# Causal attention on one core: score tiles over all 128 partition rows instead of 32-row groups

## The chip, the core and the metric

The kernel runs as one program on one core of a Trainium2 chip. Its time is device time in microseconds, from the first to the last instruction and what lies around them. Three runs of the kernel before gave 3054.45, 3061.22 and 3059.09 us, a median of 3059.09 us.

## What is computed

Four images of 64 x 64 pixels with 128 channels pass through four layers. Only layer 0 is touched by the change. After two 3 x 3 convolutions and a gate (c3) it runs causal attention over the N = 4096 pixels of an image, with queries and keys of 4 numbers and values of 16:

```python
q = f @ Wq + bq
k = f @ Wk + bk
v = f @ Wv + bv
scale = jnp.float32(np.sqrt(C // 8))
dot = jnp.einsum('bnd,bmd->bnm', q, k) / scale
mask = jnp.tril(jnp.ones((N, N), jnp.float32), -1)
dot = dot - (1.0 - mask) * 10000000000.0
dot = dot - jnp.max(dot, axis=-1, keepdims=True)
e = jnp.exp(dot) * mask
probs = e / (jnp.sum(e, axis=-1, keepdims=True) + 1e-10)
atten = jnp.einsum('bnm,bmd->bnd', probs, v)
```

Layers 1 to 3 (two self-attentions over half-resolution pixels, and a gated layer with a layer norm between them) follow and are the same in both kernels.

## The kernel before

**Tiling of layer 0.** The 4 x 4096 pixels are cut into 32 chunks of 512, eight to an image; `lc(g)` is a chunk's place in its image, 0 to 7. A chunk's queries look at the keys of the chunks 0 to `lc(g)` of its image, and the work is cut into pairs of score tiles: `pairs(g)` = 2 (lc + 1), so 72 pairs to an image and 288 in all. A pair is two matmuls that fill two PSUM banks.

**Each score is computed twice.** `score_pair` (line 476) makes scores with queries on the PSUM partitions; VectorE takes their row maximum in `max_pair` (line 1002). One chunk later, `exp_pair` on TensorE (line 522) makes them with keys on the partitions and the maximum already taken off, ScalarE's `exp_pair` (line 804) puts the exponential into `prob`, and `attend` (line 534) multiplies `prob` by the values in eight matmuls, each of which writes 32 PSUM partitions.

**The operands.** `qop` and `kop` have 128 partitions in four groups of 32 (`G32`). All four groups hold the same 18 rows: two for the maximum, in a high and a low part, and sixteen that give the product of queries and keys from high and low parts. So one group alone gives a whole score. The score pair uses groups 0 and 1, one for each of its two matmuls, and the exponent pair groups 2 and 3. A matmul with 32 rows occupies 32 of TensorE's 128 rows.

**The order on TensorE is written out by hand.** The loop runs over steps s = 0 to 34 and, in each, over 27 places u. Step s makes the second convolution of chunk s (places 0 to 17) and the first convolution of chunk s + 3 (places 18 to 26), one tap of three full-array matmuls (lines 383 to 385, 128 x 128 weights, 512 columns) at each place. Between the taps, from place 4 on, stand the score pairs of chunk `cm` = s - 1 and the exponent pairs of chunk `ce` = s - 2, the same pair number i of both side by side: `score_free`, `exp_free` (waits, and mask matmuls in bf16 for tiles on the diagonal), the score pair, the exponent pair, and at each odd i from 3 an `attend`. A step closes with `project_values` (line 448), which waits until all maxima of the step have been taken. Steps 29 to 31 have no first convolution, and steps 32 to 34 no convolution at all.

**The waits.** `score_free` lets pair i start when VectorE has reduced pair i - 1 (`s_drained`), `exp_free` when ScalarE has done exponent pair i - 1 (`exp_done`). Both stand ahead of the score pair on TensorE's queue, so what follows them waits too. The last matmul of a pair tells VectorE (`s_filled`) or ScalarE (`t_filled`).

**The blocks that result.** Where chunk `cm` is at place c of 1 to 7, 2c pairs are shared and two are score pairs alone; where it opens an image, two are shared and the 14 others are exponent pairs of the image before. Over four images that is 230 blocks of four matmuls, 58 of a score pair alone and 58 of an exponent pair alone. Of the 112 `attend` calls inside the steps, 84 follow a block of four and 28 an exponent pair alone.

Of the kernel before, what the change touches and what calls it, by code (L numbers as in the profile page):

```python
# [8 lines left out]
ALU = mybir.AluOpType  # L9
# [5 lines left out]
P = 128  # L15
# [18 lines left out]
G32 = 32  # L34
# [7 lines left out]
def chunk_ok(g):  # L42

    return 0 <= g < NG


def lc(g):

    return g % CHUNKS
# [7 lines left out]
def pairs_before(g):  # L57

    return sum(pairs(i) for i in range(max(0, g)))
# [7 lines left out]
def max_bank(g, i):  # L67

    return 0 if g == NG - 1 and i % 2 else 3


def exp_bank(g, i):

    return 3 if g == NG - 1 and i % 2 else 5
# [56 lines left out]
def build_program(nc, x, W1, b1, W2, b2, Wq, bq, Wk, bk, Wv, bv, W3, b3, gamma1,  # L131
# [3 lines left out]
    with ctx:  # L135
# [3 lines left out]
        def sem(name):  # L139
            return ctx.enter_context(nc.semaphore(name))  # L140
# [9 lines left out]
        B1, B2A, B2B, QB, KB, BL, BG, BR, BO, G1, G3, BE, MQ, MQB, MK, MKB = range(NB)  # L150
# [4 lines left out]
        with ExitStack() as one:  # L155
            def sa(name, shape, dt=F32):
                return one.enter_context(nc.sbuf_tensor(name, shape, dt))
# [22 lines left out]
            kop = sa("kop", [P, KSLOTS, CHUNK], F32R)  # L180
            qop = sa("qop", [P, 3, CHUNK], F32R)
# [7 lines left out]
            mneg = sa("mneg", [P, 2, TILES])  # L189
# [24 lines left out]
        psum = ctx.enter_context(nc.psum_tensor("psum", [P, 8, CHUNK], F32))  # L214
# [36 lines left out]
        S = {n: sem(n) for n in names_a + names_b}  # L251
# [23 lines left out]
        def kslot(g):  # L275
            return g % KSLOTS
# [101 lines left out]
        def _(pe):  # L378
            mm, tr = nc.tensor.matmul, nc.tensor.transpose
# [86 lines left out]
            def score_pair(g, i):  # L466

                tp, kc = divmod(i, lc(g) + 1)
                key = g - lc(g) + kc
                bank = max_bank(g, i)  # L470
                diag = kc == lc(g)
                width = 2 * (tp + 1) * P if diag else CHUNK
                for a in range(2):
                    t = 2 * tp + a
                    rows_ = slice(a * G32, (a + 1) * G32)
                    last = mm(psum[:, bank + a, 0:width], qop[rows_, g % 3, t * P:(t + 1) * P], kop[rows_, kslot(key), 0:width],  # L476
                              start=not diag, stop=True, skip_group_check=diag)
                last.then_inc(S["s_filled"], 1)

# [36 lines left out]
            def exp_pair(g, i):  # L516

                kc, t0 = i // 2, 2 * (i % 2)
                key = g - lc(g) + kc
                for a in range(2):  # L520
                    rows_ = slice((2 + a) * G32, (3 + a) * G32)
                    last = mm(psum[:, exp_bank(g, i) + a, :], kop[rows_, kslot(key), (t0 + a) * P:(t0 + a + 1) * P], qop[rows_, g % 3, :],  # L522
                              start=kc != lc(g), stop=True)
                last.then_inc(S["t_filled"], 1)

# [42 lines left out]
            for s in range(NG + 3):  # L568
                cm, ce, cy = s - 1, s - 2, s - 3
                for u in range(STEPS):  # L570
                    if u == 1 and chunk_ok(cy):
                        attend(cy, lc(cy))
                    if u == 2 and chunk_ok(ce):
                        max_rows(ce)
                    if u == 3 and s + 5 < NG:
                        transpose_x(s + 5)
                    if u == 4 and chunk_ok(cm):
                        transpose_c3(cm)
                    if u == 12 and chunk_ok(cy) and s < NG:
                        attention_out(cy)  # L580
                    if s < NG:
                        if u < 2 * TAPS:
                            conv2_tap(s, u % TAPS, u < TAPS)
                        elif s + 3 < NG:
                            conv1_tap(s + 3, u - 2 * TAPS)
                    for i in share(units(s), u, 4):
                        score, exps = chunk_ok(cm) and i < pairs(cm), chunk_ok(ce) and i < pairs(ce)
                        if score:
                            score_free(cm, i)
                        if exps:  # L590
                            exp_free(ce, i)
                        if score:
                            score_pair(cm, i)
                        if exps:
                            exp_pair(ce, i)
                        if exps and i >= 3 and i % 2 == 1:
                            attend(ce, (i - 3) // 2)
                    if u == 23 and s < NG:
                        project(s)
# [127 lines left out]
            for b in range(B):  # L727
# [14 lines left out]
                for s in range(GROUPS + 3):  # L742
# [19 lines left out]
                    if 0 <= f < GROUPS:  # L762
# [4 lines left out]
                        for h in range(H2G):  # L767
                            last = tr(psum[:, 5, h * P:(h + 1) * P], oT[:, f % 2, h * P:(h + 1) * P], ident[:])
# [190 lines left out]
        def _(dve):  # L959
            tt, ts, stt = nc.vector.tensor_tensor, nc.vector.tensor_scalar, nc.vector.scalar_tensor_tensor  # L960
# [52 lines left out]
            dve.wait_ge(w_loaded, W_LOADS)  # L1013
            dve.wait_ge(pool_set, POOL_SET)

            for w_, col, k in ((0, QB, 0.25), (1, KB, 1.0)):
                wide = sq[:, w_, :].rearrange("p (g c) -> p g c", c=G32)[:, :, 2:18].rearrange("p g (i d) -> p g i d", d=DQK)
                for i in range(4):
                    ts(wide[:, :, i, :], wqk[:, w_].unsqueeze(1).to_broadcast([P, 4, DQK]), k, None, ALU.mult).then_inc(dve_set, 1)
                sel = rowsel[:, :, 2:18].rearrange("p g (i d) -> p g i d", d=DQK)  # L1020
                for g in range(4):
                    tt(seltmp[:, 4 * g:4 * g + 4, :], sel[:, g], bqk[:, w_].unsqueeze(1).to_broadcast([P, 4, DQK]), ALU.mult).then_inc(dve_set, 1)
                dve.wait_ge(dve_set, 10 + 10 * w_)
                red(bias[:, col:col + 1], seltmp[:, :, :].rearrange("p a d -> p (a d)"), AX.X, ALU.add).then_inc(dve_set, 1)
                dve.wait_ge(dve_set, 11 + 10 * w_)
                ts(bias[:, col:col + 1], bias[:, col:col + 1], k, None, ALU.mult).then_inc(dve_set, 1)
# [23 lines left out]
            for s in range(NG + 3):  # L1050
# [50 lines left out]
                if chunk_ok(cm):  # L1101
                    dve.wait_ge(S["s_drained"], pairs_before(cm + 1))
                    red(mneg[:, 0, :], mpart[:, :, 0:lc(cm) + 1], AX.X, ALU.max).then_inc(S["max_step"], 1)
                    dve.wait_ge(S["max_step"], 3 * cm + 1)

                    ts(mneg[:, 1, :], mneg[:, 0, :], -1.0, 1e9, ALU.mult, ALU.min).then_inc(S["max_step"], 1)
                    dve.wait_ge(S["max_step"], 3 * cm + 2)
                    nc.vector.tensor_copy(mnegh[:], mneg[:, 1, :]).then_inc(S["max_step"], 1)
                    dve.wait_ge(S["max_step"], 3 * cm + 3)
                    ms_ = mstat[:, :, :].rearrange("p t (g c) -> p t g c", c=G32)  # L1110
                    mh_ = mnegh[:].bitcast(F32)
                    nc.vector.tensor_copy(ms_[:, :, :, 0], mh_.unsqueeze(2).to_broadcast([P, TILES, 4]))
                    tt(ms_[:, :, :, 1], mneg[:, 1, :].unsqueeze(2).to_broadcast([P, TILES, 4]), mh_.unsqueeze(2).to_broadcast([P, TILES, 4]),
                       ALU.subtract).then_inc(S["m_ready"], 1)
# [324 lines left out]
```

## Time and profile before

| what | before |
| --- | --- |
| median of three runs | 3059.09 us |
| the profiled execution | 3053.26 us |
| its span, first to last instruction | 3051.4 us |
| TensorE (PE) matmuls, busy | 2738.0 us, 90% of the span |
| TensorE weight loads (PEld), busy | 1934.4 us |
| VectorE (DVE), busy | 1353.4 us |
| ScalarE (ACT), busy | 1249.4 us |
| mean granted TensorE clock | 0.939 of 2.4 GHz |

How to read it: matmuls are pipelined, so the busy time of one counts from its start to the end of its way through the array, and those of neighbours overlap. What a matmul costs is the distance between its start and the start of the next one. Weight loads are listed as an engine of their own, PEld, and may lie under the matmul before. Layer 0 runs from the start to about 1355 us, the rest behind it.

### The profile page before, as it was taken

How to read it: one execution, taken by the hardware profiler on the slowest of the kernel's cores; microseconds unless marked ns; L12 is line 12 of the kernel's file. 1: busy time of each engine (PE TensorE's matmuls, PEld its weight loads, DVE VectorE, ACT ScalarE, POOL GpSimd, SP SyncE). 2: the span in 40 equal slices, each digit the busy share in tenths (PEclk: the TensorE clock that was granted, in tenths of full speed). 3: DMA queues.
4: the chain of work that ended last, by engine and by line, in shares of the span. 5: the costliest groups of instructions: out<-in, count | busy, mean ns of one | idle time of the engine just before them, and what ended most of it. 6: DMA issues, size and time to landing. Idle time of an engine off the chain costs nothing.

```text
span 3051.4 us, 33798 instructions
## 1 busy us (share of the span) xinstructions
PE 2738.0 (90%) x13160; PEld 1934.4 (63%) x13192; DVE 1353.4 (44%) x2139; ACT 1249.4 (41%) x2030; POOL 524.8 (17%) x564
## 2 busy tenths in 40 slices
PE   7999999999999999779969989869899789898698
PEld 6655556555655465337747867757677568677577
DVE  3345524553455344533483342563433733335733
ACT  2233333343333423345434444444444444444443
POOL 2100001000100000001061111151111521111611
PEclk9999999999999999969989999979999899999799
DMA  3000000000000000200000010000100000000001
GB/s 83 18 21 21 11 21 21 21 21 21 21 21 8 15 14 15 66 11 1 1 1 1 15 42 1 0 1 1 51 6 1 1 0 15 15 1 1 1 1 28
DMA packets 91004, 46.72 MB, mean 15 GB/s; under 512 B 5088, under 2 KB 90848, under 8 KB 90848
## 3 DMA queue, kind: packets, MB, share of 16 engines
q1 hardware_dynamic: 90848, 44.56, 5.3%
q8 instruction: 107, 1.75, 0.2%
q14 instruction: 49, 0.40, 0.0%
HBM read 27.78 MB, written 16.78 MB: 15 GB/s over the span
## 4 chain that ended last, share of the span: by engine, by line
PE 78%; DVE 11%; ACT 4%; issue 3%; POOL 3%; DMA 0%; DVEq 0%; SPq 0%; ACTq 0%; POOLq 0%
PE psum L383 21%; PE psum L384 19%; PE psum L385 19%; PE psum L534 5%; PE psum L476 4%; DVE mpart L1002 3%; PE psum L699 2%; PE psum L448 1%; DVE pg L1162 1%; PE psum L522 1%; DVE xn L1128 1%; PE psum L514 1%; ACT pg L905 1%; PE psum L390 1%; ACT prob L804 1%
## 5 line engine op out<-in xcount | busy, mean ns | idle before, releaser
L1162 DVE TENSOR_TENSOR pg<-res,pg 128x1024 fp32r<-128x1024 f32 x256 | 313.6, 1225 | 838.9 <-ACT pg L905 838.9
L1002 DVE TENSOR_REDUCE mpart<-psum 128x2 f32<-128x1024 f32 (+1 forms) x288 | 335.9, 1167 | 445.0 <-PE psum L476 445.0
L804 ACT ACTIVATE prob<-psum 128x1024 f32<-128x1024 f32 x288 | 293.9, 1024 | 438.9 <-PE psum L522 438.9
L905 ACT ACTIVATE pg<-res 128x1024 fp32r<-128x1024 f32 x256 | 271.5, 1060 | 383.9 <-PE psum L385 382.7
L383 PE MATMUL psum<-pg,t_planes 128*128 128x512 f32 x1024 | 414.4, 405 | 10.4 <-issue 10.4
L384 PE MATMUL psum<-pg,t_planes 128*128 128x512 f32 x1024 | 407.4, 398 | 0.0
L385 PE MATMUL psum<-pg,t_planes 128*128 128x512 f32 x1024 | 407.4, 398 | 0.0
L383 PE MATMUL psum<-xn_planes 128*128 128x512 f32 x640 | 264.7, 414 | 74.5 <-POOL xn_planes L1333 46.0
L896 ACT ACTIVATE res<-psum 128x1024 f32<-128x1024 f32 x192 | 196.6, 1024 | 231.1 <-PE psum L385 231.1
L383 PE MATMUL psum<-planes,w2h 128*128 128x512 f32 x576 | 270.9, 470 | 4.5 <-DVE planes L979 4.5
L1345 POOL COPY kept<-res 128x512 f32<-128x512 f32 x192 | 118.2, 635 | 819.2 <-ACT res L896 819.2
L384 PE MATMUL psum<-xn_planes 128*128 128x512 f32 x640 | 256.4, 401 | 0.0
L385 PE MATMUL psum<-xn_planes 128*128 128x512 f32 x640 | 255.7, 400 | 0.0
L384 PE MATMUL psum<-planes,w2h 128*128 128x512 f32 x576 | 238.3, 414 | 0.0
L385 PE MATMUL psum<-planes,w2l 128*128 128x512 f32 x576 | 237.9, 413 | 0.0
L383 PEld LDWEIGHTS psum<-pg,t_planes 128*128 128x128 f32 x1024 | 194.3, 190 | 55.3 <-issue 13.5
L385 PEld LDWEIGHTS psum<-pg,t_planes 128*128 128x128 f32 x1024 | 193.8, 189 | 46.9
L384 PEld LDWEIGHTS psum<-pg,t_planes 128*128 128x128 f32 x1024 | 194.0, 189 | 41.9
L383 PEld LDWEIGHTS psum<-xn_planes 128*128 128x128 f32 x640 | 124.0, 194 | 107.4 <-issue 61.3
L383 PEld LDWEIGHTS psum<-planes,w2h 128*128 128x128 f32 x576 | 113.2, 197 | 116.4 <-issue 103.6
L534 PE MATMUL psum<-prob,vaug 128*32 128x512 f32 x1152 | 177.2, 691 | 0.0
L476 PE MATMUL psum<-kop,qop 32*128 32x512 f32 (+1 forms) x576 | 143.4, 493 | 17.7 <-ACT prob L804 10.0
(220 smaller groups left out, 4236.8 us busy)
## 6 DMA issues: line engine op xcount, KB each, us to landing
xin<-in_x SPq DMA_DIRECT2D x32, 256.0 KB, 3.2
obuf<-in_x SPq DMA_DIRECT2D x32, 256.0 KB, 2.8
after_layer<-obuf SPq DMA_DIRECT2D x32, 256.0 KB, 2.2
xt_a<-after_layer SPq DMA_DIRECT2D x4, 1024.0 KB, 8.0
xt_b<-after_layer SPq DMA_DIRECT2D x4, 1024.0 KB, 10.1
out_x<-xt_a SPq DMA_DIRECT2D x16, 256.0 KB, 2.9
out_x<-xt_b SPq DMA_DIRECT2D x16, 256.0 KB, 2.9
prob<-in_L_conv_W SPq DMA_DIRECT2D x1, 1152.0 KB, 8.4
```

What stands on the lines that cost most here:

```text
L383: mm(o, wh, xh, start=start, stop=False)
L384: mm(o, wh, xl, start=False, stop=False)
L385: return mm(o, wl, xh, start=False, stop=stop)
L476: last = mm(psum[:, bank + a, 0:width], qop[rows_, g % 3, t * P:(t + 1) * P], kop[rows_, kslot(key), 0:width], start=not diag, stop=True, ...
L534: last = mm(psum[q * G32:(q + 1) * G32, bP, :], vaug[:, (key % VSLOTS) * TILES + q, :], prob[:, (e + q // 2) % 4, q % 2, :], start=n == 0, ...
L699: last = tr(psum[:, pair + q, t * P:(t + 1) * P], store[KEPT[Q, J]][t][:, (j % TILES) * P:(j % TILES + 1) * P], ident[:])
L804: a(prob[:, e % 4], psum[:, exp_bank(g, i):exp_bank(g, i) + 2, :], ACT.Exp).then_inc(S["exp_done"], 1)
L896: a(pexp[:, j % 2], psum[:, pair:pair + 2, :], ACT.Copy if mirrored[0] else ACT.Exp, accum_out=zsum[:, ih, j:j + 1]).then_inc(S["p_ready"], 1)
L905: a(Ph[:, j % 2], pexp[:, j % 2], ACT.Copy).then_inc(S["ph_ready"], 1)
L1002: red(mpart[:, 2 * tp:2 * tp + 2, kc], psum[:, bank:bank + 2, 0:width], AX.X, ALU.max).then_inc(S["s_drained"], 1)
L1162: tt(Pl[:, j % 2], pexp[:, j % 2], Ph[:, j % 2].bitcast(F32), ALU.subtract).then_inc(S["pl_ready"], 1)
L1345: nc.gpsimd.tensor_copy(store[KEPT[j // TILES, 2 * ih + q]][j % TILES], pexp[:, j % 2, q * CHUNK:(q + 1) * CHUNK]).then_inc(S["kept_done"], 1)
```

## The change

Both matmuls of a score pair and both of an exponent pair take all 128 partitions of `qop` and `kop` in place of one group of 32. The four groups hold the same rows, so each matmul now adds up four copies of the score. To make up for it the query weights and bias are scaled by 0.25 / 4 in place of 0.25, and the negative maximum that is added to `qop` by a quarter as well. The number of instructions on each engine, their order, their waits and the PSUM banks are the same; the diff is all of it.

```diff
@@ score_pair, on TensorE
                 for a in range(2):
                     t = 2 * tp + a
-                    rows_ = slice(a * G32, (a + 1) * G32)
-                    last = mm(psum[:, bank + a, 0:width], qop[rows_, g % 3, t * P:(t + 1) * P], kop[rows_, kslot(key), 0:width],
+                    last = mm(psum[:, bank + a, 0:width], qop[:, g % 3, t * P:(t + 1) * P], kop[:, kslot(key), 0:width],
                               start=not diag, stop=True, skip_group_check=diag)
@@ exp_pair, on TensorE
                 for a in range(2):
-                    rows_ = slice((2 + a) * G32, (3 + a) * G32)
-                    last = mm(psum[:, exp_bank(g, i) + a, :], kop[rows_, kslot(key), (t0 + a) * P:(t0 + a + 1) * P], qop[rows_, g % 3, :],
+                    last = mm(psum[:, exp_bank(g, i) + a, :], kop[:, kslot(key), (t0 + a) * P:(t0 + a + 1) * P], qop[:, g % 3, :],
                               start=kc != lc(g), stop=True)
@@ on VectorE
-            for w_, col, k in ((0, QB, 0.25), (1, KB, 1.0)):
+            for w_, col, k in ((0, QB, 0.25 / 4), (1, KB, 1.0)):
...
-                    ts(mneg[:, 1, :], mneg[:, 0, :], -1.0, 1e9, ALU.mult, ALU.min).then_inc(S["max_step"], 1)
+                    ts(mneg[:, 1, :], mneg[:, 0, :], -0.25, 0.25e9, ALU.mult, ALU.min).then_inc(S["max_step"], 1)
```

## Rows read from the trace of the kernel before

**Rows 1.** The page, part 4: the last chain's time by line, share of span.

```profile
PE psum L383 21%; PE psum L384 19%; PE psum L385 19%; PE psum L534 5%; PE psum L476 4%; DVE mpart L1002 3%; PE psum L699 2%; PE psum L448 1%; DVE pg L1162 1%; PE psum L522 1%; DVE xn L1128 1%; PE psum L514 1%; ACT pg L905 1%; PE psum L390 1%; ACT prob L804 1%
```

**Rows 2.** Groups by line, TensorE, 60 to 1355 us: busy, mean ns, idle before, releasers.

```profile
L522 PE MATMUL psum<-qop,kop 32*128 32x512 f32 x576 | 148.2, 512 | 4.2 <-ACT prob L804 3.3 <-DVE qop L1057 0.8
L476 PE MATMUL psum<-kop,qop 32*128 32x512 f32 (+1 forms) x576 | 143.4, 493 | 17.7 <-ACT prob L804 10.0 <-DVE mpart L1002 7.4 <-issue 0.2
...
L514 PE MATMUL psum<-mask_k,identb 128*128 128x512 bf16 x96 | 31.8, 385 | 11.5 <-DVE mpart L1002 7.4 <-ACT prob L804 1.9 <-issue 0.5
...
L500 PE MATMUL psum<-mask_q,identb 128*128 128x256 bf16 (+1 forms) x128 | 21.9, 253 | 9.0 <-DVE mpart L1002 9.0
```

**Rows 3.** Timeline, PE, a block of four without attend: start us, us, engine, line.

```profile
617.60 0.41 PE L385 MATMUL psum<-planes,w2l 128*128 128x512 f32 x1
617.94 0.50 PE L476 MATMUL psum<-kop,qop 32*128 32x512 f32 x2
617.94 0.50 PE L522 MATMUL psum<-qop,kop 32*128 32x512 f32 x2
618.37 0.50 PE L383 MATMUL psum<-planes,w2h 128*128 128x512 f32 x1
618.71 0.41 PE L384 MATMUL psum<-planes,w2h 128*128 128x512 f32 x1
```

**Rows 4.** Timeline, PE, a block of four with attend behind it.

```profile
613.04 0.40 PE L385 MATMUL psum<-planes,w2l 128*128 128x512 f32 x1
613.37 0.50 PE L476 MATMUL psum<-kop,qop 32*128 32x512 f32 x2
...
613.81 1.06 PE L534 MATMUL psum<-prob,vaug 128*32 128x512 f32 x8
```

**Rows 5.** Timeline, PE, first and last of eleven full-array matmuls in a row.

```profile
637.06 0.39 PE L384 MATMUL psum<-c3l,sqh 128*128 128x512 f32 x1
...
639.42 0.41 PE L385 MATMUL psum<-planes,w1l 128*128 128x512 f32 x1
```

**Rows 6.** Timeline, PE, attend directly behind a full-array matmul.

```profile
122.56 0.41 PE L385 MATMUL psum<-planes,w2l 128*128 128x512 f32 x1
122.90 1.07 PE L534 MATMUL psum<-prob,vaug 128*32 128x512 f32 x8
```

**Rows 7.** Timeline, all engines, behind the block of rows 3; brackets: idle, releaser.

```profile
618.48 1.23 DVE L1002 TENSOR_REDUCE mpart<-psum 128x2 f32<-128x1024 f32 x1 [3.34 <-PE psum L476]
618.52 1.02 ACT L804 ACTIVATE prob<-psum 128x1024 f32<-128x1024 f32 x1 [2.97 <-PE psum L522]
...
619.76 0.50 PE L476 MATMUL psum<-kop,qop 32*128 32x512 f32 x2 [0.40 <-DVE mpart L1002]
```

**Rows 8.** Timeline, all engines, the last score pair of a step.

```profile
641.85 0.51 PE L476 MATMUL psum<-kop,qop 32*128 32x512 f32 x2
642.39 1.23 DVE L1002 TENSOR_REDUCE mpart<-psum 128x2 f32<-128x1024 f32 x1 [0.87 <-PE psum L476]
...
643.67 1.91 PE L448 MATMUL psum<-wv,c 128*128 128x32 f32 x8 [1.32 <-DVE mpart L1002]
```

**Rows 9.** Timeline, PE, two of the 128 x 130 matmuls of attention_out.

```profile
616.06 0.28 PE L550 MATMUL psum<-mxh,atth 128*128 128x130 f32 x1
616.17 0.27 PE L551 MATMUL psum<-mxh,attl 128*128 128x130 f32 x1
```

**Rows 10.** The end of layer 0, by stretches: us, busy of PE, PEld, DVE, ACT, POOL; granted clock, DMA.

```profile
1283.00:1355.00 72.00, 54.88 (x293) 20.24 (x294) 31.06 (x49) 33.46 (x38) 0.00 (x0) 0.72 0.06 14
```

**Rows 11.** Timeline, all engines, two blocks of step 32, which has no convolution.

```profile
1313.04 0.79 PE L476 MATMUL psum<-kop,qop 32*128 32x512 f32 x2
...
1313.92 1.02 ACT L804 ACTIVATE prob<-psum 128x1024 f32<-128x1024 f32 x1 [1.58 <-PE psum L522]
1315.09 0.79 PE L476 MATMUL psum<-kop,qop 32*128 32x512 f32 x2 [1.25 <-ACT prob L804]
```

**Rows 12.** Timeline, PEld, a weight load inside the stream of rows 5.

```profile
637.07 0.19 PEld L385 LDWEIGHTS psum<-c3h,sql 128*128 128x128 f32 x1
```

## The prediction, as put on record before the run

> **What bounds the kernel now.** I read the chain of waits first, by line. Its three largest lines are the full-array matmuls of the helper `three`, and the score and attention matmuls stand there too, at 4%, 5% and 1% [rows 1]: TensorE sets the pace, so what counts is when one of its matmuls can start after another. Then I read the groups of layer 0. The exponent matmuls, the score matmuls and the two kinds of mask were held up for 4.2 + 17.7 + 11.5 + 9.0 = 42.4 us in all [rows 2], small beside a stretch of about 1300 us. Most blocks therefore find their data ready, and work added to TensorE's queue lengthens the step.
>
> The timeline then gives prices. In a block of four, the score pair and the exponent pair start together, and the next convolution matmul follows after 0.43 us [rows 3]. Four row groups do run at once. But the block waits 0.33 us behind the last full-array matmul, and the first matmul behind it takes 0.34 us until its successor starts. In a plain stream, eleven starts lie 639.42 - 637.06 = 2.36 us apart, 0.236 us each [rows 5], so changing the way the array is divided costs about 0.10 us on either side of the block. The other engines come later: VectorE and ScalarE begin 0.54 and 0.58 us after the block's start [rows 7].
>
> **The change part by part.** It takes away no instruction and no wait; it alters how far apart starts lie. A full-array matmul is taken at 0.236 us, also where it has 512 new columns and other weights each time. The stream of rows 5 is just that, with a weight load of 0.19 us [rows 12] under the matmul before.
>
> *Block of four, no attend (230 - 84 = 146).* From the last convolution matmul ahead to the second one behind it is 618.71 - 617.60 = 1.11 us now [rows 3]. Then it is six steps of 0.236, 1.42 us. That is +0.31 us each, 45.3 us.
>
> *Block of four, attend behind (84).* From the matmul ahead to attend is 613.81 - 613.04 = 0.77 us now [rows 4]. Then four steps of 0.236 lead to the last exponent matmul, and attend, which divides the array by columns, starts 0.34 us behind that, as behind any full-array matmul [rows 6]: 1.28 us. The change of division is paid by attend in either kernel. +0.51 us each, 42.8 us.
>
> *Pairs alone.* Two matmuls in row groups cost what four do. 30 exponent pairs without attend and 30 score pairs inside a step go from 1.11 to four steps of 0.236, 0.94 us: -0.17 us each, -10.2 us. 28 exponent pairs with attend go from 0.77 to 0.47 + 0.34 = 0.81 us: +1.1 us.
>
> *End of a step (28 of the score pairs alone).* `project_values` waits for the last maximum: 643.67 - 641.85 = 1.82 us [rows 8], of which 0.54 lie ahead of the reduction. With the second score matmul starting 0.24 us after the first and lasting 0.40, as in the stream [rows 5], plus the 0.04 us from end to reduction, that is 0.68: +0.14 us each, 3.9 us.
>
> *Narrow tiles.* 64 score matmuls on the diagonal have 256 columns. Their price lies between 0.11 us, that of 130 columns [rows 9], and 0.236; I take 0.13, nearer the first, because half the columns of 0.236 is 0.12. -6.8 us against the sums above, and 0 at the other end.
>
> *Blocks bound by their round trip.* Where one tap alone lies between two blocks, the second waited for VectorE: 619.76 - 617.94 = 1.82 us from start to start [rows 7]. Some 20 slots look like that. Then TensorE's own work takes 7 x 0.236 = 1.65 us, but ScalarE is later: the fourth matmul starts at 0.71, ends at 1.11, ScalarE starts 0.08 behind it, takes 1.02, and TensorE goes on 0.05 later: 2.26 us. So the wait for VectorE becomes one for ScalarE, and the slot grows by 0.44 in place of 0.31: +2.6 us. Where two taps lie between, TensorE needs 10 x 0.236 = 2.36 us and nobody waits.
>
> *Steps without convolution.* At the end of layer 0 the mean granted clock is 0.72 [rows 10], so part of it runs at 1.2 GHz. There two blocks without attend are 1315.09 - 1313.04 = 2.05 us apart, and it is ScalarE that TensorE waits for [rows 11]. At 1.2 GHz a step is at most 2 x 0.236 = 0.47 us, so the fourth matmul starts 1.4 us late. With its 0.8 us, ScalarE's 1.02 and 0.2 of handing over the round is at most 3.4 us; at 2.4 GHz it is 2.26. So each of the 14 blocks of step 32 costs between 0.2 and 1.4 us where 0.31 or 0.51 is in the sums: -2 to +14 us. I take +4, because the busier TensorE may also keep the higher level in part.
>
> *VectorE's scalings.* Another constant in the same instructions: nothing.
>
> Sum: 45.3 + 42.8 - 10.2 + 1.1 + 3.9 - 6.8 + 2.6 + 4 = 82.7 us, all in layer 0. The profiled execution took 3053.26 us, span 3051.4, and gives 3136. It lies 5.8 us below the median of 3059.09, so on the median's scale the forecast is 3059 + 83 = 3142 us, 2.7% slower.
>
> The Trainium skill weighs in for the kernel before, more than the rows do. Its page "TensorE: Matmul & The Clock Gate", Part 3, "Measured speedup vs the span model", has four matmuls of 32 rows and 512 columns run 3.07 times as fast together as one by one. By it the four would take 3.07 x 0.43 = 1.32 us in place of 4 x 0.236 = 0.94, an estimate, and 230 blocks would cost about 87 us more. The rows show 0.94 / 0.43 = 2.2 times, without the price of entering and leaving.
>
> **The rivals.**
>
> *A, weight loads in the open: larger.* If the weights of a block came in only after the matmul ahead had run, each start would lie later by what a matmul shows with its weights exposed, 0.50 in place of 0.40 us [rows 3, 5]. 230 x 4 x 0.10 = 92 us more: 3059 + 83 + 92 = 3234. Against it: the stream of rows 5 hides every load. What speaks for it is that a block's waits stand directly ahead of its matmuls. Chance 0.04.
>
> *B, the round trip through ScalarE decides: larger.* The exponent pair is full 0.6 us later than now. If ScalarE's other work falls into that gap, blocks without attend pay the 0.44 of the round and not 0.31, 146 x 0.13 = 19 us, and step 32 stays at the lower clock, 10 us. 3059 + 83 + 29 = 3171. For it: ScalarE already ended some waits [rows 2]. Against: with two taps between, TensorE's own 2.36 us is over the 2.26. Chance 0.20.
>
> *C, the waits soak it up: smaller.* If the 42.4 us of waits in front of the blocks [rows 2] all vanish under the longer queue, 3059 + 83 - 42 = 3100. For it: VectorE's data would be there when TensorE comes. Against: a block whose wait is for the pair just ahead moves along with it. Chance 0.14.
>
> *D, matmuls into four different banks overlap more closely: faster.* The stream of rows 5 adds up into one bank for long stretches, a block fills four. Let x be the distance of its matmuls. A block of four without attend then costs 0.47 + 4x against 1.11, one with attend 0.236 + 4x + 0.10 against 0.77, a pair alone the same with 2x. Over the 146, 84, 60 and 28 of them that is 1096 x less 180 us, and 4 us more for the step ends: it turns faster below x = 0.16. At the 0.11 of the 130-column matmuls [rows 9], the closest starts of full-array matmuls that I found, it is 56 us less: 3003. Against it: 512 columns have lain at 0.236 us with weights changing each time. Chance 0.03.
>
> The skill names such a spacing: the same page, "Back-to-back issue gap", states about 131 ns for each matmul of 512 columns in a sustained stream of weight loads and matmuls, at which D would be, as an estimate, 33 us faster, 3026. The 0.236 us of rows 5 disagrees with it.
>
> **How the numbers follow.** The forecast, +83 us, has chance 0.57, with 3125 to 3160 of its own (the narrow tiles at either price and step 32 at either end are 20 us). A 0.04, B 0.20, C 0.14, D 0.03, and 0.02 that gains and losses cancel. The range takes in C and B and leaves out A, D and the cancelling: 3100 to 3176. What a measurement of this kernel tells from no change is about 0.2%, 6 us. Faster by more than that: D, 0.03; within it 0.02; slower 0.95.
>
> **What would show it.** Right: score and exponent matmuls 0.23 to 0.25 us apart, the first of them 0.24 behind the convolution and the convolution 0.24 behind the last, attend 0.34 behind it; VectorE starts 0.68 us after a block's first matmul and ScalarE 1.2. The stretch of layer 0 is about 83 us longer, the rest unchanged. Wrong: starts 0.33 us apart (A); TensorE's idle time for ScalarE in many slots with two taps (B); the 42.4 us nearly gone (C); starts under 0.16 us apart (D). A change behind layer 0, which runs the same instructions, would be none of these.

## The result, and the profile after

The changed kernel takes 3126.28 us (median of four runs, 3120.31 to 3135.43), the kernel before, run beside it, 3056.77. The ratio is 1.023, 95% interval 1.0214 to 1.0247: slower, by 65 to 75 us. The forecast was +83 us, with 3100 to 3176 as its range.

The page of the changed kernel, parts 1 and 4 (busy time of each engine, and the last chain by line):

```profile
PE 2810.3 (90%) x13192; PEld 2079.0 (66%) x13192; DVE 1349.1 (43%) x2139; ACT 1251.5 (40%) x2030; POOL 525.2 (17%) x564
...
PE psum L383 19%; PE psum L384 18%; PE psum L385 18%; PE psum L532 5%; PE psum L475 4%; PE psum L520 4%; PE psum L697 2%; DVE mpart L1000 2%; ACT prob L802 2%; PE psum L448 1%; PE psum L513 1%; DVE pg L1160 1%; DVE xn L1126 1%; ACT pg L903 1%; PE psum L390 1%
```

The change removes two lines, so score matmuls are now L475, exponent matmuls L520 (1% of the chain before, 4% now, against [rows 1]). VectorE and ScalarE are as busy as before. The profiled execution took 3128.3 us, span 3126.5, 75.1 more than before. Layer 0 (its last attend) ends at 1428.3 us in place of 1353.5, 74.8 later: nearly all of it is there.

The timeline of TensorE shows a block of four with attend, one without, and a score pair alone; a row with x2 is a pair whose second matmul starts about 0.23 us after the first:

```profile
641.49 0.40 PE L385 MATMUL psum<-planes,w2l 128*128 128x512 f32 x1
641.73 0.63 PE L475 MATMUL psum<-kop,qop 128*128 128x512 f32 x2
642.20 0.63 PE L520 MATMUL psum<-qop,kop 128*128 128x512 f32 x2
642.76 1.06 PE L532 MATMUL psum<-prob,vaug 128*32 128x512 f32 x8
...
646.50 0.40 PE L385 MATMUL psum<-planes,w2l 128*128 128x512 f32 x1
646.74 0.63 PE L475 MATMUL psum<-kop,qop 128*128 128x512 f32 x2
647.21 0.63 PE L520 MATMUL psum<-qop,kop 128*128 128x512 f32 x2
647.67 0.40 PE L383 MATMUL psum<-planes,w2h 128*128 128x512 f32 x1
647.91 0.41 PE L384 MATMUL psum<-planes,w2h 128*128 128x512 f32 x1
...
671.64 0.41 PE L385 MATMUL psum<-planes,w1l 128*128 128x512 f32 x1
671.88 0.63 PE L475 MATMUL psum<-kop,qop 128*128 128x512 f32 x2
672.35 0.40 PE L383 MATMUL psum<-planes,w1h 128*128 128x512 f32 x1
672.58 0.40 PE L384 MATMUL psum<-planes,w1h 128*128 128x512 f32 x1
```

From 646.50 to 647.91 are 1.41 us, against 1.11 in [rows 3], and from 641.49 to attend 1.27, against 0.77 in [rows 4]. Over all blocks between convolutions at the full clock, without waits or masks, the medians are 1.41 and 1.26; pairs alone take 0.94 (671.64 to 672.58) in place of 1.11. The first score matmul follows the convolution after 0.24 us, the convolution follows the last exponent matmul after 0.23: the 0.10 us that each side of a block cost before are gone.

The waits in front of the blocks, by group, TensorE, 60 to 1430 us:

```profile
L475 PE MATMUL psum<-kop,qop 128*128 128x512 f32 (+1 forms) x576 | 191.6, 414 | 19.1 <-ACT prob L802 18.9 <-issue 0.2
L520 PE MATMUL psum<-qop,kop 128*128 128x512 f32 x576 | 183.2, 401 | 4.0 <-ACT prob L802 3.3 <-DVE qop L1055 0.8
...
L513 PE MATMUL psum<-mask_k,identb 128*128 128x512 bf16 x128 | 38.6, 383 | 8.4 <-ACT prob L802 8.1 <-DVE mpart L1000 0.3
...
L499 PE MATMUL psum<-mask_q,identb 128*128 128x256 bf16 (+1 forms) x128 | 21.7, 251 | 9.8 <-DVE mpart L1000 9.5
```

They add up to 41.3 us against 42.4 in [rows 2], but the releaser is another: in front of the score matmuls it was VectorE for 7.4 us and ScalarE for 10.0, now ScalarE for 18.9. The timeline of all engines shows why:

```profile
1322.48 0.63 PE L475 MATMUL psum<-kop,qop 128*128 128x512 f32 x2
...
1323.15 1.23 DVE L1000 TENSOR_REDUCE mpart<-psum 128x2 f32<-128x1024 f32 x1 [1.15 <-PE psum L475]
...
1323.61 1.02 ACT L802 ACTIVATE prob<-psum 128x1024 f32<-128x1024 f32 x1 [1.35 <-PE psum L520]
...
1324.78 0.70 PE L475 MATMUL psum<-kop,qop 128*128 128x512 f32 x2 [0.50 <-ACT prob L802]
```

VectorE starts 0.67 us behind the block's start, ScalarE 1.13; the round closes after 2.30 us, through ScalarE. In [rows 7] it closed after 1.82, through VectorE.

### The profile page after: what moved, and what is told of

Read it like the earlier page. It is cut to its first block, busy times and chain, and to the rows that moved or that the text cites. A ratio compares the mean times of both kernels' runs of the same rounds, so it can differ in the third digit from the quotient of the medians.

```text
span 3126.5 us, 33830 instructions
## 1 busy us (share of the span) xinstructions
PE 2810.3 (90%) x13192; PEld 2079.0 (66%) x13192; DVE 1349.1 (43%) x2139; ACT 1251.5 (40%) x2030; POOL 525.2 (17%) x564
## 4 chain that ended last, share of the span: by engine, by line
PE 79%; DVE 9%; ACT 5%; POOL 4%; issue 3%; DMA 0%; DVEq 0%; SPq 0%; ACTq 0%; POOLq 0%
PE psum L383 19%; PE psum L384 18%; PE psum L385 18%; PE psum L532 5%; PE psum L475 4%; PE psum L520 4%; PE psum L697 2%; DVE mpart L1000 2%; ACT prob L802 2%; PE psum L448 1%; PE psum L513 1%; DVE pg L1160 1%; DVE xn L1126 1%; ACT pg L903 1%; PE psum L390 1%
## 5 line engine op out<-in xcount | busy, mean ns | idle before, releaser
L383 PE MATMUL psum<-planes,w2h 128*128 128x512 f32 x576 | 258.2, 448 | 4.4 <-DVE planes L977 4.4
L384 PE MATMUL psum<-planes,w2h 128*128 128x512 f32 x576 | 237.4, 412 | 0.0
L384 PEld LDWEIGHTS psum<-pg,t_planes 128*128 128x128 f32 x1024 | 193.0, 188 | 41.3
L475 PE MATMUL psum<-kop,qop 128*128 128x512 f32 (+1 forms) x576 | 191.6, 414 | 19.1 <-ACT prob L802 18.9
L520 PE MATMUL psum<-qop,kop 128*128 128x512 f32 x576 | 183.2, 401 | 4.0 <-ACT prob L802 3.3
```

Of the source, the lines that this page charges most:

```text
L383: mm(o, wh, xh, start=start, stop=False)
L384: mm(o, wh, xl, start=False, stop=False)
L475: last = mm(psum[:, bank + a, 0:width], qop[:, g % 3, t * P:(t + 1) * P], kop[:, kslot(key), 0:width], start=not diag, stop=True, skip_gro ...
L520: last = mm(psum[:, exp_bank(g, i) + a, :], kop[:, kslot(key), (t0 + a) * P:(t0 + a + 1) * P], qop[:, g % 3, :], start=kc != lc(g), stop=True)
```

## The experiments

The theory under test: a block costs 0.236 us for each matmul that shares rows with the one before, and about 0.10 us whenever the array's division changes. Its first rival is that only the number of full-array matmuls counts; a second question, which the result raised, is where the 8 us between the forecast's sum and the trace went.

**Half of the change: the scores alone.** In this and the following diffs `...` marks what is left out.

```diff
-                    last = mm(..., qop[rows_, g % 3, t * P:(t + 1) * P], kop[rows_, kslot(key), 0:width],
+                    last = mm(..., qop[:, g % 3, t * P:(t + 1) * P], kop[:, kslot(key), 0:width],
...
-                    ts(mneg[:, 1, :], mneg[:, 0, :], -1.0, 1e9, ALU.mult, ALU.min)
+                    ts(mneg[:, 1, :], mneg[:, 0, :], -0.25, 1e9, ALU.mult, ALU.min)
```

> Half of the change: the score pair takes all 128 rows, the exponent pair stays in two row groups. The queries keep their scale, and the row maximum, now of four copies, is scaled by a quarter, so the output is the same. Theory (each change of the array's division costs about 0.10 us on top of 0.236 us for each full-array matmul): a block of four goes from 1.11 to 0.236 + 0.236 + 0.33 + 0.43 + 0.34 = 1.57 us, one with attend from 0.77 to 1.23, so +106 us for 230 blocks, -5 for 30 pairs alone, +4 at the step ends, -7 for narrow tiles: +98 us against the kernel before, or about +90 if the half-rate clock shrinks as it did with the whole change; in any case slower than the whole change (+75). Rival (only the number of matmuls over all rows counts): half of the whole change, +37 us.

Measured: 3137.34 us, ratio 1.0267 (1.0243 to 1.0291), +80 us. TensorE's timeline, a block with attend:

```profile
611.65 0.40 PE L385 MATMUL psum<-planes,w1l 128*128 128x512 f32 x1
611.89 0.62 PE L475 MATMUL psum<-kop,qop 128*128 128x512 f32 x2
612.45 0.50 PE L521 MATMUL psum<-qop,kop 32*128 32x512 f32 x2
612.88 1.06 PE L533 MATMUL psum<-prob,vaug 128*32 128x512 f32 x8
```

The exponent pair starts 0.56 us after the scores (0.23 + 0.33), and attend comes 1.23 us behind the convolution, as priced. Half of the change costs more than the whole: the rival's +37 is out. The block prices hold (1.57 and 1.22 us in the median), the time falls short of their +98, as with the whole change.

**The other half: the exponents alone.**

```diff
-                    last = mm(..., kop[rows_, kslot(key), (t0 + a) * P:(t0 + a + 1) * P], qop[rows_, g % 3, :],
+                    last = mm(..., kop[:, kslot(key), (t0 + a) * P:(t0 + a + 1) * P], qop[:, g % 3, :],
...
-            a(prob[:, e % 4], psum[:, exp_bank(g, i):exp_bank(g, i) + 2, :], ACT.Exp)
+            a(prob[:, e % 4], psum[:, exp_bank(g, i):exp_bank(g, i) + 2, :], ACT.Exp, scale=0.25)
```

> The other half of the change: the exponent pair takes all 128 rows, the score pair stays in two row groups; the exponential's input is scaled by a quarter, so the output is the same. Theory (change of division costs): a block of four goes from 1.11 to 0.33 + 0.43 + 0.236 + 0.236 + 0.236 = 1.47 us, one with attend from 0.77 to 0.33 + 0.43 + 0.236 + 0.34 = 1.34: +53 and +48 us, -5 + 1 for exponent pairs alone: +97 us, or about +90 with less half-rate clock; slower than the whole change. Rival (only the number of matmuls over all rows counts): +37 us.

Measured: 3183.8 us, ratio 1.0403 (1.0377 to 1.043), +123 to 127 us, more than expected.

```profile
616.97 0.39 PE L385 MATMUL psum<-planes,w2l 128*128 128x512 f32 x1
617.29 0.50 PE L476 MATMUL psum<-kop,qop 32*128 32x512 f32 x2
617.72 0.73 PE L521 MATMUL psum<-qop,kop 128*128 128x512 f32 x2
618.29 0.40 PE L383 MATMUL psum<-planes,w2h 128*128 128x512 f32 x1
```

The first exponent matmul starts 0.43 us behind the scores, but the convolution follows it only after 0.57 us and not after 0.47: the first matmul in a new division holds its successor up by 0.10, and the expectation had left that out. With it a block takes 1.57 us (+0.46) and one with attend 1.42 (+0.65): 67 + 55 - 4 = 118 us; the starts at the blocks add up to 125 us more in the trace. The rival is out here too.

**Row groups of 64.**

```diff
-                    rows_ = slice(a * G32, (a + 1) * G32)
+                    rows_ = slice(a * 2 * G32, (a + 1) * 2 * G32)
...
-                    rows_ = slice((2 + a) * G32, (3 + a) * G32)
+                    rows_ = slice(a * 2 * G32, (a + 1) * 2 * G32)
```

The query scale and the factor of the negative maximum, which this diff leaves out, are halved to match.

> Row groups of 64: the two matmuls of a score pair take rows 0 to 63 and 64 to 127, and so do the two of an exponent pair; scales are halved to match, the output is the same. Theory (matmuls in different rows start together, those in the same rows 0.236 us apart, changing the division costs 0.10 us on either side): a block of four goes from 1.11 to 0.33 + 0.236 + 0.43 + 0.34 = 1.34 us, one with attend from 0.77 to 1.00: +0.23 us for 230 blocks, +53 us against the kernel before, between it and the whole change. Rival (halves do not run together): four starts 0.236 apart and both changes of division, 1.75 us: +140 us.

Measured: 3074.74 us, ratio 1.0068 (1.0045 to 1.0091), +18 us by the medians, +21 by the ratio.

```profile
616.72 0.40 PE L385 MATMUL psum<-planes,w2l 128*128 128x512 f32 x1
617.05 0.50 PE L476 MATMUL psum<-kop,qop 64*128 64x512 f32 x2
617.39 0.40 PE L522 MATMUL psum<-qop,kop 64*128 64x512 f32 x2
617.72 0.51 PE L383 MATMUL psum<-planes,w2h 128*128 128x512 f32 x1
618.06 0.40 PE L384 MATMUL psum<-planes,w2h 128*128 128x512 f32 x1
...
619.35 0.50 PE L476 MATMUL psum<-kop,qop 64*128 64x512 f32 x2
...
621.29 0.50 PE L476 MATMUL psum<-kop,qop 64*128 64x512 f32 x2 [0.31 <-ACT prob L804]
```

The halves of a pair run together, the two pairs one after the other, and the block takes 1.34 us, as priced. The sum was too high: where one tap lies between two blocks, the round takes 621.29 - 619.35 = 1.94 us, 0.12 more than before and not 0.23. The distances between starts at the blocks add up to 41 us more than before, and 20 us were saved outside them.

**What was saved outside the blocks.** I added up all distances between matmul starts in layer 0. Those at score, exponent and mask matmuls, with the first one behind a block, are 82.9 us more in the changed kernel than before. The rest, 4307 distances between the same instructions in the same order, is 7.7 us less. Matched one to one, by the level of the granted clock that held for most of each:

| level before and after, GHz | distances | change |
| --- | --- | --- |
| 2.4 and 2.4 | 3762 | +2.2 us |
| 1.2 and 1.2 | 187 | +0.2 us |
| 1.2 and 2.4 | 225 | -25.5 us |
| 2.4 and 1.2 | 133 | +15.3 us |

So the saving is the clock's: where the level stayed, nothing got cheaper, and where it changed, the sum is -10.2 us. The other runs say the same. Outside the blocks the scores alone have -17.1 us, of which -16.7 where the level changed, the halves -19.7, of which -18.3, the exponents alone +1.4, of which +0.2. Behind its first 60 us, layer 0 has 143 us at 1.2 GHz before and 96 after (123 with the scores alone, 89 with halves, 154 with the exponents alone).

Before, the first convolutions of most steps run at the lower level, after the step's end has left TensorE idle for VectorE's last maximum [rows 8]. To test whether that wait is what costs the clock, five matmuls that nobody reads went into it, in both kernels:

```diff
+                if g >= 2 and lc(g - 1) >= 1:
+                    pe.wait_ge(S["exp_done"], pairs_before(g - 1))
+                    for t in range(5):
+                        mm(psum[:, bT, :], w2h[:, t, 0:C], c1h[:, lc(g) * ROWS:(lc(g) + 1) * ROWS, 0:W], start=True, stop=True)
                 if g >= 1:
                     pe.wait_ge(S["s_drained"], pairs_before(g))
```

> The kernel before with five matmuls of 512 columns that nobody reads put into the wait at the end of 27 steps (before project_values waits for the last maximum; into a score bank of the exponent pairs that is free by then); the output is the same. Theory (the idle wait at the step's end is what lets TensorE's clock fall to the lower level for the start of the next step): half-rate time in layer 0 falls from 143 us to under 100, the five matmuls (1.2 us) lie inside the wait of 1.3 us, and the time falls by 15 to 35 us. Rival (the clock falls for something else): half-rate time stays and the time changes by 0 to +10 us.

> The same five matmuls in the changed kernel. Theory: half-rate time in layer 0 falls from 96 us to under 65, the time by 8 to 25 us; the difference to the kernel before with the same five matmuls is 78 to 86 us, the sum of the block prices, since the part of the difference that came from the clock is gone. Rival: the difference stays at 70 to 75 us.

Measured: 3017.79 us (ratio 0.9868, 0.9845 to 0.9891) and 3100.59 us (1.0136, 1.0113 to 1.016). The kernel before gains 41 us, the changed one 26, and the difference between them becomes 82.8 us. Stretches with the granted clock (the last three columns: clock, DMA share, GB/s), of a step's end and start in the kernel before:

```profile
643.00:650.00 7.00, 6.33 (x22) 3.73 (x23) 3.50 (x10) 0.60 (x1) 0.00 (x0) 0.51 0.00 0
```

and of the same place with the five matmuls:

```profile
622.00:629.00 7.00, 6.58 (x36) 3.42 (x34) 5.07 (x11) 1.23 (x2) 0.00 (x0) 1.00 0.00 0
```

whose timeline of TensorE reads:

```profile
624.52 0.50 PE L480 MATMUL psum<-kop,qop 32*128 32x512 f32 x2
624.95 1.46 PE L448 MATMUL psum<-planes,w2h 128*128 128x512 f32 x5
626.34 1.08 PE L452 MATMUL psum<-wv,c 128*128 128x32 f32 x8
```

From the last score pair to `project_values` it is as long as before (1.82 us from 624.52 to 626.34), and the lower level is gone there. Layer 0 keeps 58 us of it in the kernel before, 54 of them in its last 116 us, and 24 in the changed one, 20 of them in its last 64. That the wait at the step's end costs the clock is shown by this.

The difference of 82.8 us lies in the theory's range, but it is weaker evidence on the shortfall than the table. The changed kernel still runs less at 1.2 GHz. With the filled wait counted to the blocks, its distances outside them are still 5.6 us less (in place of 7.7), and the two profiled executions lie 78.7 us apart, against 75.1 without the five matmuls.

**Two more with the same five matmuls**, to see whether the shortfalls of the first runs have the same cause. The edits are those above, together.

> The score pair on all 128 rows as in the run e1_score_full, with the five unread matmuls. Theory: against the kernel before with the same five matmuls (3017.8 us) it is 95 to 108 us slower, the 98 of its block prices, 3113 to 3126. Rival: the 80 us of the runs without them, 3098.

> Row groups of 64 as in the run e2_halves, with the five unread matmuls in the step-end wait. Theory (the 32 us by which e2_halves fell short of its 53 came from the clock): against the kernel before with the same five matmuls (3017.8 us) it is 45 to 58 us slower, 3063 to 3076. Rival (blocks of halves are cheaper than their starts show): 18 to 25 us slower, 3036 to 3043.

Measured: 3124.29 us (1.0205, 1.017 to 1.0239) and 3048.36 us (0.9975, 0.9965 to 0.9984). Against 3017.79 that is +106 us for the scores alone: the theory holds. Counted the same way, what they save outside the blocks shrinks from 17.1 to 4.4 us, so most of that shortfall was the clock that the step's end costs. For the halves it is +31 us, between theory and rival. The distances at the blocks come to 41 us more there. Those outside are still 9.1 us less, 7.6 of it where the level changed, so part of the clock's effect is still in. Why the block sum is 41 and not 53 I can say only for the round of 1.94 us; the rest stays open.

**A version that uses both findings.** Pairs that stand alone are cheaper over all rows (0.94 against 1.11 us), blocks of four in row groups. So 27 score pairs and 21 exponent pairs take all rows:

```diff
-                            score_pair(cm, i)
+                            score_pair(cm, i, full=score_full(cm, i))
...
-                            exp_pair(ce, i)
+                            exp_pair(ce, i, full=exp_full(ce, i))
...
+                        m_ = mpart[:, 2:4, lc(cm) - 1]
+                        ts(m_, m_, 0.25, None, ALU.mult).then_inc(S["m_fixed"], 1)
...
-            a(prob[:, e % 4], psum[...], ACT.Exp)
+            a(prob[:, e % 4], psum[...], ACT.Exp, scale=0.25 if exp_full(g, i) else 1.0)
```

> The kernel before, but with all 128 rows where a pair stands alone between convolution taps: 27 score pairs (their maxima scaled by a quarter by one small VectorE operation a chunk) and 21 exponent pairs without attend (the exponential's input scaled by a quarter); the output is the same. Theory: each such pair goes from 1.11 to 0.94 us, 48 x 0.17 = 8 us faster than before (ratio 0.997). Rival: the pairs alone sit in front of waits that take the gain back, 0 us.

> The row-group kernel with all 128 rows for 48 pairs that stand alone, and with the five unread matmuls in the step-end wait; the output is the same. Theory: the two gains add up, 10 us from the pairs and 15 to 35 from the clock, ratio 0.985 to 0.992. Rival: only the 10 us of the pairs, 0.996.

Measured: 3044.18 us, ratio 0.9962 (0.9946 to 0.9978), 12 us faster where 8 were expected, and with the five matmuls 3012.15 us, 0.9852 (0.9829 to 0.9876), the fastest of all. The pairs alone fell from 1.11 to 0.94 us in the trace. What the pairs add to the five matmuls, 0.9868 to 0.9852, lies inside the intervals of both.

## Why the prediction came out as it did

**What bounds the kernel** was right: TensorE's starts set the time, and the waits in front of the blocks stayed nearly the same in sum.

**The block prices** were right to 0.02 us: +0.30 and +0.50 us measured where +0.31 and +0.51 were forecast, -0.17 for a pair alone, +0.04 for an exponent pair with attend. The sum over the blocks was 82.7 in the forecast and 82.9 in the trace. Part of that closeness is luck. In steps 32 to 34 the blocks came to 5.0 us, where the forecast's terms make about 8, and all others to 77.8, where they make about 75. A pair of 256-column scores costs 0.18 us less than one of 512, where the forecast has 0.21, and a step's end 0.12 more, where it has 0.14.

**The steps without convolution** were mis-sized. The forecast put 4 us on top of the block prices for step 32; with them its 14 blocks make about 10, and the pairs alone of these steps take off 1.6. Steps 32 to 34 together took 2.9 us more than before (69.9 us from the last `project_values` against 67.0). The granted clock there:

```profile
1358.00:1430.00 72.00, 56.31 (x290) 27.29 (x291) 28.98 (x48) 32.53 (x37) 0.00 (x0) 0.93 0.02 5
```

It is 0.93 in place of the 0.72 of [rows 10]. The forecast had named a higher level there as possible and had given it too little weight.

**The step that failed** is "the rest unchanged": the sum held all matmuls outside the blocks at their old price. Inside layer 0 they took 7.7 us less, -10.2 where the clock's level changed and +2.4 elsewhere, since less of the stretch ran at 1.2 GHz. With that the trace's 75 us follow, at the upper end of the 65 to 75 us that the runs give.

**The rivals.** A, weight loads in the open, did not come: starts inside a block are 0.23 to 0.24 us apart. B was half there: the round through ScalarE takes the place of VectorE's, 2.30 us where 2.26 was worked out, and the 20 slots of that kind grew by 8.3 us where 20 x 0.44 makes 8.8. But blocks two taps apart do not feel it, as forecast: none of the 118 waited. C did not come: the waits are 41.3 us after 42.4. D did not come: matmuls into four banks in turn start 0.23 to 0.24 us apart, too. The Trainium skill's page "TensorE: Matmul & The Clock Gate", "Back-to-back issue gap", states about 131 ns for 512 columns in a sustained stream. The trace does not agree: its closest spacing of the convolutions' matmuls is 224 ns.

**Row packing's worth.** Inside the block, four matmuls take 0.94 us one by one and 0.43 together, 2.2 times as fast. The changing of the division takes 0.20 of the 0.51 us back, 0.10 ahead of the first matmul in the new division and 0.10 behind it, so that with entry and exit it is 1.41 against 1.11. The Trainium skill's page "TensorE: Matmul & The Clock Gate", Part 3, "Measured speedup vs the span model", states 3.07 times; why it is 2.2 here stays open. The Trainium skill's page "TensorEngine Tiling (Array Packing)", "Key Properties", says that a change of tiling mode drains the engine. The trace fits that by the two delays of 0.10 us; that a drain is their cause no row shows.

## What to carry to other kernels

Price a packed block from the start of the last matmul ahead to the second one behind it. The two changes of division take from what packing saves inside, so that four matmuls gain from row groups here (1.11 against 1.41 us) and two lose (1.11 against 0.94). Do not mix packed and full matmuls inside one block: either half of this change alone cost more than the whole. And before a forecast holds the rest of a stretch constant, look at its granted clock: here the edits moved the price of matmuls that they do not touch, by 1 to 20 us.

## What the runs showed of the hardware that I had not expected

Behind a step's end with a wait of 1.3 us the following convolutions ran at 1.2 GHz (granted clock 0.51 from 643 to 650 us). Five unread matmuls in that wait of 27 steps gave 41 us back, 1.3% of the kernel, without lengthening it where I looked (1.82 us from the last score pair to `project_values` in both).

A bf16 mask matmul and the full-array score matmul behind it start much closer together than two score matmuls do, 0.03 us in the median against 0.24. In the changed kernel, TensorE, the last pair of a step:

```profile
673.83 0.34 PE L499 MATMUL psum<-mask_q,identb 128*128 128x256 bf16 x2 [0.60 <-DVE mpart L1000]
673.98 0.70 PE L475 MATMUL psum<-kop,qop 128*128 128x512 f32 x2
```

The two masks start 0.12 us apart, so the second at 673.95, and the score 0.03 us after it. The score pair then takes 0.70 us where it takes 0.63 behind a convolution [for instance at 646.74 above], so part of what is saved at the start comes back. No run separates the two.
